# Score masks of five of the eight query blocks made by GpSimd instead of VectorE

## The diff under test

GpSimd makes the masks of query blocks 3 to 7, after it has split x1 into its parts, with its own semaphore; VectorE keeps blocks 0 to 2. In the preparation of the first batch GpSimd makes them as its first work. The loads of the adjacency and VectorE's score tiles wait for the engine that makes the mask. `PREPARED`, the table of semaphore counts, follows (`bias_made=3`, `bias_pooled=5`).

```diff
@@ -54,6 +54,7 @@
 PSLOTS = 3
 BIAS_SLOTS = 4
 BIAS_AHEAD = 2
+VECTOR_BIAS = 3
 TILES = NT * H
 COLUMNS = ("bv", "bq", "bk", "bd", "bri", "brh", "bzi", "bzh", "bni", "bnh")
 ALL_01 = N // 4
@@ -349,8 +350,10 @@
                                  ).then_inc(s[f"recip_in{mh}"], 16)
 
                 def load_adj(n, i):
-                    if up("bias_made", i - 1) > 0:
+                    if 2 <= i < 2 + VECTOR_BIAS:
                         sp.wait_ge(s["bias_made"], up("bias_made", i - 1))
+                    elif up("bias_pooled", i - 1 - VECTOR_BIAS * int(i >= 2)) > 0:
+                        sp.wait_ge(s["bias_pooled"], up("bias_pooled", i - 1 - VECTOR_BIAS * int(i >= 2)))
                     sp.dma_start(adj_n[i % 2][:, :], a["adj"][n, i * P:(i + 1) * P, :]).then_inc(s[f"adjn_in{i % 2}"], 16)
 
                 def load_adjT(n, i):
@@ -1405,9 +1408,12 @@
                         for u in range(done[0], done[0] + count):
                             t, h = ORDER[u]
                             if h == 0:
-                                if not update or t >= BIAS_AHEAD:
+                                if t < VECTOR_BIAS and (not update or t >= BIAS_AHEAD):
                                     make_bias(t)
-                                dve.wait_ge(s["bias_made"], up("bias_made", t + 1))
+                                if t < VECTOR_BIAS:
+                                    dve.wait_ge(s["bias_made"], up("bias_made", t + 1))
+                                else:
+                                    dve.wait_ge(s["bias_pooled"], up("bias_pooled", t + 1 - VECTOR_BIAS))
                             dve.wait_ge(s["score_ps"], up("score_ps", u + 1))
                             slots = SLOTS if update else FIRST_SLOTS
                             if up("exp_made", u - slots + 1) > 0:
@@ -1666,6 +1672,18 @@
 
 
             def gpsimd_program(pool):
+                def make_bias(t):
+
+                    if not prepare:
+                        return
+                    pool.wait_ge(s[f"adjn_in{t % 2}"], up(f"adjn_in{t % 2}", 16 * (t // 2 + 1)))
+                    if t >= BIAS_SLOTS:
+                        pool.wait_ge(s["score_sb"], up("score_sb", LAST_USE[t - BIAS_SLOTS] + 1))
+                    elif update:
+                        pool.wait_ge(s["score_sb"], up("score_sb", 0))
+                    pool.tensor_scalar(bias[t % BIAS_SLOTS][:, :], adj_n[t % 2][:, :], 0.0, NOEDGE,
+                                      ALU.is_equal, ALU.mult).then_inc(s["bias_pooled"], 1)
+
                 def finish(f, b, mh):
 
                     pool.wait_ge(s["mv2_made"], up("mv2_made", 4 * (f + 1)))
@@ -1708,6 +1726,8 @@
                             pool.wait_ge(s["stack_moved11"], up("stack_moved11", PART))
                         pool.tensor_tensor(x1c[:, half, :], rest[:, half, :], upper(rest[:, half, :]), ALU.subtract).then_inc(s["x1c_made"], 1)
                     pool.dma_start(x1_dram[b].rearrange("(t p) d -> p t d", p=P), x1[:, :, :]).then_inc(s["x1_saved"], 16)
+                    for t in range(VECTOR_BIAS, NT):
+                        make_bias(t)
 
                 def scale_x1():
 
@@ -1718,6 +1738,9 @@
 
                 if general:
                     scale_x1()
+                if not update:
+                    for t in range(VECTOR_BIAS, NT):
+                        make_bias(t)
                 if attend:
                     if before:
                         finish(0, b - 1, 1)
```

More of the change, by code:

```diff
@@ L93 @@
 FIRST_FORMER = [max([f for f in range(r) if first_bank(f) == first_bank(r)], default=None) for r in range(TILES + 2)]
[L96 to L100, removed]
+PREPARED = dict(adjn_in0=64, adjn_in1=64, adjt_in0=32, adjt_in1=32, adjt_in2=32, adjt_in3=32, bias_made=3,
+                bias_pooled=5, edge_made=8, excess_exp=1, excess_made=1, exp_made=64, hi_made=8, lo_made=8,
+                more_made=1, more_read=8, proj_ps=8, recsum_made=1, score_ps=64, score_sb=64, shift_moved0=16,
+                shift_moved1=16, shift_out=32, shift_ps=2, shift_rounded=2, shift_sb=2, stack_moved00=192,
+                stack_moved01=192, stack_moved10=384, stack_moved11=192, sum_shifted=1, vals_ps=4, vals_sb=4)
 UPDATED = dict(agg_ps=4, agg_sb=4, att_sb=4, cnt_ps=1, cnt_sum=1, counts_out=16, counts_ps=1, counts_sb=1,
@@ L245, in graph_kernel @@
         names = """full_made setup_in late_in wv_in bias_ps setup_made bo_in xT_in x1_in adjn_in0 adjn_in1 adjt_in0 adjt_in1 adjt_in2 adjt_in3
-            proj_ps hi_made lo_made stack_moved00 stack_moved01 stack_moved10 stack_moved11 vals_ps vals_sb bias_made edge_made more_read
+            proj_ps hi_made lo_made stack_moved00 stack_moved01 stack_moved10 stack_moved11 vals_ps vals_sb bias_made bias_pooled edge_made more_read
             score_ps score_sb exp_made shift_ps shift_sb shift_moved0 shift_moved1 recsum_made shift_rounded excess_made excess_exp sum_shifted
```

## The program it belongs to

```python
q = (x @ Wq + bq).reshape(b, n, H, HD)
k = (x @ Wk + bk).reshape(b, n, H, HD)
v = (x @ Wv + bv).reshape(b, n, H, HD)
scores = jnp.einsum('bnhd,bmhd->bhnm', q, k) * scale
scores = jnp.where((adj == 0)[:, None, :, :], -jnp.inf, scores)
attn = jax.nn.softmax(scores, axis=-1)
h = jnp.einsum('bhnm,bmhd->bnhd', attn, v).reshape(b, n, d) @ Wo + bo
x = layernorm(h + x) * gamma + beta
...
mask = (adj[None] == labels[:, None, None, None])
weight = mask / (jnp.sum(mask, axis=-1, keepdims=True) + EPS)
agg = jnp.einsum('dbmn,bnh->bmdh', weight, hid).reshape(b, n, D * H)
out = relu(agg @ Wd.T + bd)
r = sigmoid(out @ Wri.T + bri + hid @ Wrh.T + brh)
z = sigmoid(out @ Wzi.T + bzi + hid @ Wzh.T + bzh)
n = tanh(out @ Wni.T + bni + r * (hid @ Wnh.T + bnh))
out = layernorm((1.0 - z) * n + z * hid) * gamma1 + beta1
```

## Where the time went without the edit

| | before |
|---|---|
| median of 3 runs | 1908.69 us (1905.04 to 1910.1) |
| profiled execution | 1909.26 us, span 1907.7 us |
| granted TensorE clock, mean | 0.948 |
| TensorE busy | 1771.8 us (93%) |
| VectorE busy | 1627.4 us (85%) |
| ScalarE busy | 1359.3 us (71%) |
| GpSimd busy | 192.0 us (10%) |
| masks on VectorE (L1360) | 64, 0.676 to 1.940 us, median 0.686 |

### Profiler output for the unedited kernel

How to read it: one execution, slowest core, us unless ns; L and a number is a source line. 1 busy time by engine, 2 the same in 40 slices (tenths; PEclk the granted TensorE clock), 3 DMA queues, 4 the chain that set the end, 5 groups by cost and what they waited for, 6 DMA issues and landing times. The chain is left out here.

```text
span 1907.7 us, 21928 instructions
## 1 busy us (share of the span) xinstructions
PE 1771.8 (93%) x7374; PEld 833.8 (44%) x7397; DVE 1627.4 (85%) x2464; ACT 1359.3 (71%) x2005; POOL 192.0 (10%) x160
## 2 busy tenths in 40 slices
PE   7879999899999999899998999999999999989894
PEld 2433454435444354443544344443554335543342
DVE  5898988898899988999888988889889998889722
ACT  2887678875887758876788758887588776887321
POOL 0000021001011020110200101100201102011202
PEclk8759999899998999999998999989999899989997
DMA  6613432234312442033422343124430244210000
GB/s 162 187 61 106 92 121 81 85 94 111 110 46 85 100 127 100 24 112 91 131 88 85 77 99 130 56 74 111 127 98 25 96 94 133 99 40 29 17 18 23
DMA packets 70645, 169.04 MB, mean 89 GB/s; under 512 B 14129, under 2 KB 26482, under 8 KB 70514
## 3 DMA queue, kind: packets, MB, share of 16 engines
q1 hardware_dynamic: 66050, 150.83, 27.4%
q0 software_dynamic: 4480, 16.78, 2.5%
HBM read 99.89 MB, written 17.33 MB: 61 GB/s over the span
## 5 line engine op out<-in xcount | busy, mean ns | idle before, releaser
L1114 ACT ACTIVATE scores<-scores,negmax 128x1024 f32<-128x1024 f32 x480 | 549.0, 1145 | 157.9 <-DVE negmax L1418 155.8
L1373 DVE TENSOR_TENSOR ground<-ground,edge 128x1024 f32<-128x1024 f32 x512 | 595.4, 1218 | 52.7 <-ACT ground L1091 52.6
L1091 ACT ACTIVATE ground<-SP 128x1024 f32<-128x1024 f32 x512 | 497.1, 1026 | 200.5 <-PE SP L659 195.7
L1418 DVE CUSTOM_DVE_ANT_0 scores<-SP,bias 128x1024 f32<-128x1024 f32 x472 | 566.4, 1221 | 57.8 <-PE SP L522 33.2
L659 PE MATMUL SP<-qst,kst 97*128 97x512 f32 x1024 | 381.3, 480 | 6.4 <-ACT ground L1091 2.1
L522 PE MATMUL SP<-kst,qst 96*128 96x512 f32 x896 | 357.7, 495 | 20.2 <-DVE negmax L1418 19.7
L659 PEld LDWEIGHTS SP<-qst,kst 97*128 97x128 f32 x1024 | 177.7, 202 | 254.2 <-ACT ground L1091 204.2
L682 PE MATMUL GP<-ground,vals 128*32 128x512 f32 x2048 | 281.8, 623 | 3.0 <-DVE ground L1373 2.7
L522 PEld LDWEIGHTS SP<-kst,qst 96*128 96x128 f32 x896 | 158.0, 190 | 160.2 <-issue 72.7
L1672 POOL TENSOR_SCALAR small<-mv 128x4 f32<-128x4 f32 x16 | 9.7, 605 | 847.4 <-DVE mv L1299 847.4
L1114 ACT ACTIVATION_READ_ACCUMULATOR scores<-scores,negmax 128x1 f32 x480 | 90.2, 188 | 0.0
(11 more groups left out here) (153 smaller groups left out, 2012.6 us busy)
## 6 DMA issues: line engine op xcount, KB each, us to landing
adj_n<-in_adj SPq DMA_DIRECT2D x64, 512.0 KB, 4.3
turned<-in_adjT SPq DMA_DIRECT2D x32, 512.0 KB, 4.4
kst<-adj_t SPq DMA_DIRECT2D x120, 128.0 KB, 2.4
qst<-scores SPq DMA_DIRECT2D x84, 128.0 KB, 2.4
xT<-in_xT SPq DMA_DIRECT2D x8, 1024.0 KB, 8.0
qst<-final SPq DMA_DIRECT2D x128, 64.0 KB, 2.0
adj_t<-in_adjT SPq DMA_DIRECT2D x16, 512.0 KB, 3.9
x1c<-in_adjT SPq DMA_DIRECT2D x16, 512.0 KB, 3.5
```

The lines of the kernel that those rows point to most:

```text
L1091: act.activation(probs[q % PSLOTS][:, 2 * hp:2 * hp + 2, :], SP[p % 2][:, :].rearrange("p (h n) -> p h n", h=2), ACT.Exp).then_inc(s["prob ...
L1114: act.activation(tile, tile, ACT.Exp, scale=-1.0, bias=negmax[:, h, t:t + 1], accum_out=rowsum[:, h, t:t + 1]).then_inc(s["exp_made"], 1)
L1373: dve.tensor_tensor(tile, tile, bc(edge[:, t, j % NH * HALF:(j % NH + 1) * HALF], [P, 2, HALF]), ALU.min).then_inc(s["prob_masked"], 1)
L1418: dve.tensor_tensor_reduce(out=tile, in0=bank[:, :], in1=bias[t % BIAS_SLOTS][:, :], scale=-1.0, scalar=-NEG_INF, op0=ALU.add, op1=ALU.min ...
```

## A guess before measuring

It took VectorE as the bound around the last two masks and TensorE elsewhere. Of 4.7 us a batch taken off VectorE it counted 1.7 us, 12 us in all, giving 1897 us, range 1885 to 1907.

## Timing with the edit

About level: a run takes 0.43% less time than it did.

The changed kernel takes 1901.17 us (median of 6 runs, 1898.05 to 1902.6) against 1909.96 us for the kernel before (6 runs, 1905.04 to 1911.13). The ratio is 0.9957, with a 95% interval of 0.9944 to 0.9970: a gain of 0.43%, 8.2 us (the two medians lie 8.8 us apart). The profiled executions have spans of 1907.7 and 1900.9 us.

The account below looks back on a forecast made before the run.

Parts of the forecast that it names:

- the gain at 12 us: Score stage, all batches: 1.7 us a batch counted as saved by moving five masks off VectorE, 12 us in all.
- the 36 us taken off VectorE: Five masks a batch: 33 us over seven batches plus 3.4 us in the first preparation, were all on the path.
- masks 6 and 7 fall in a stretch in which VectorE is the bound: Last two masks of a batch: VectorE hardly rests there; moving them frees 2.6 us, of 1.7 us a batch counted.
- 3 to 5 fall where VectorE soon waits again: Masks of blocks 3 to 5: VectorE soon waits again for TensorE or ScalarE, so their saving is off the path.
- a mask takes GpSimd 2.1 us and none comes late: Idle GpSimd: a same-size operation took 2.1 us; each mask's slot comes free over 10 us before first use.
- contention stretches VectorE's edge conversions by up to 1.2 us: GpSimd masks meeting VectorE's edge conversions may stretch them by 1.2 us, mostly where VectorE waits anyway; slower overall: chance 0.09.

## Afterwards

### Why the forecast was right, and which term of it was not

The main cause: in the score stage TensorE's order of work sets the time, so only the part of VectorE's saving that shortens a stop of TensorE stays. The five masks cost VectorE 4 x 0.69 + 1.93 = 4.7 us a batch, and about 0.75 us of that stays. With GpSimd's masks cut to a quarter of their columns, so that VectorE is spared as much and GpSimd has 1.07 instead of 3.63 us of work for each, the kernel took 1902.4 us, no less than the changed kernel's 1901.2 us (1910 us before). So it is not GpSimd's work that keeps the rest of the saving back.

- **The direction and the time.** The forecast was 1897 us, between 1885 and 1907, faster; the kernel took 1901.2 us, ratio 0.9957 (0.9944 to 0.9970). It put the gain at 12 us, and it was 8.2 us. That the time still fell into the range is in part luck: the gain came from other masks than the forecast had said.
- **The forecast said that most of the 36 us taken off VectorE would not shorten the kernel.** This held. VectorE's busy time fell by 29.8 us and the span by 6.8 us; its waits for score matmuls rose from 33.2 to 51.6 us.
- **The forecast said that masks 6 and 7 fall in a stretch in which VectorE is the bound and carry the gain of 1.7 us a batch, while 3 to 5 fall where VectorE soon waits again.** This is the step that failed, in size and in place. What stays is 0.74 us in a typical batch, 0.54 us of it from mask 3 and 0.2 us from mask 5. Mask 7 brings 1.97 us and loses them within four tiles: VectorE then waits 2.43 us for TensorE, which has no pause between 774 and 780 us because it multiplies the gates in front of the next scores. With masks 6 and 7 alone on GpSimd the kernel took 1914.8 us, ratio 1.0023 (1.0014 to 1.0033), so by themselves the two bring nothing; with mask 3 alone it took 1906.1 us, 0.9977 (0.9967 to 0.9988), about half of the gain; with masks 3 to 5 it took 1903.8 us, 0.9965 (0.9952 to 0.9979). What the traces show masks 6 and 7 to add to those three is 0.75 us once, in the preparation of the first batch, and nothing in the seven others. The prediction took a stretch in which VectorE rests little for one in which it is the bound. The row that it needed is TensorE's own wait: 1.05 us before the score matmuls at 716.68 us, right behind mask 3, fell to 0.51 us.
- **The forecast said that a mask takes GpSimd 2.1 us and none comes late.** The duration was wrong, 3.63 us. It did not matter: in the changed kernel VectorE never waits for a mask. From the second batch on each is done 6.0 us or more before its first tile (in the first preparation the earliest is done 0.5 us before), and with masks of 1.07 us the time was the same.
- **The forecast said that contention stretches VectorE's edge conversions by up to 1.2 us, mostly where VectorE waits anyway.** The size and the small cost held for the change, the instruction did not: in each of seven batches one gate operation of VectorE, where mask 6 had stood, took 1.06 instead of 0.69 us, and only in the first preparation one edge conversion took 1.54 us. With shorter GpSimd masks the 0.37 us became a wait for ScalarE. It does not hold for every choice of masks. With masks 6 and 7 alone on GpSimd, VectorE's own mask 5 meets GpSimd's mask 6 and takes 1.52 us in six of seven batches, TensorE then waits 0.88 us, and the kernel is slower than before. In the full change mask 5 itself has left VectorE, and VectorE's instructions beside GpSimd's mask 6 keep their usual times.

The Trainium skill's page "SBUF — State Buffer", section "Who interferes with whom", says that VectorE and GpSimd share a pair of ports, and that in VectorE's two-port modes the one that issues first holds the pair for its whole instruction while the other is blocked. The traces agree in part. The mask of 1.93 us in the kernel before ends at 779.24 us, after the GpSimd instruction that it meets (776.33 to 778.69 us), and with masks 6 and 7 moved VectorE's mask keeps its 0.69 us in the one batch where it starts first. But the mask of 1.52 us ends at 740.44 us, 2.07 us before GpSimd's, so it was not blocked for the whole instruction, and a conversion that was not stretched at all stands in the last section.

### What to carry to other kernels

Price an instruction taken off an engine at the stops of the fullest engine that it shortens, and not at the busy time of the engine it leaves: here TensorE's idle time before score matmuls fell by 4.6 us where VectorE's work fell by 29.8 us. A stretch in which an engine does not rest is no proof that it is the bound; look at what the neighbour in the chain does right after the stretch, since a neighbour without a pause there takes the gain back within a few instructions. When work goes to GpSimd, look at which VectorE instruction runs when its semaphore lets it start: both may wait on the same event, and then they meet in nearly every round (here in six of seven batches).

### What the runs showed of the hardware

A mask (tensor_scalar, int32 to bf16, 128 x 1024) took GpSimd 3.63 us and VectorE 0.69 us. GpSimd's subtractions of the same size, with an f32 tensor and its upper bf16 halves as inputs, took 1.89 us (f32 result) and 2.12 us (bf16 result), so the one-input form with an int32 source was the slower one. A quarter of the columns took 1.07 us, so (3.63 - 1.07) / 768 = 3.3 ns went to each further column.

Not every VectorE conversion that lies inside a GpSimd mask is stretched. These are the timelines of VectorE and of GpSimd in the changed kernel:

```profile
735.73 0.69 DVE L1501 TENSOR_SCALAR edge<-adj_t 128x1024 bf16<-128x1024 int32 x1
736.33 1.22 DVE L1424 CUSTOM_DVE_ANT_0 scores<-SP,bias 128x1024 f32<-128x1024 f32 x1
737.47 0.69 DVE L1501 TENSOR_SCALAR edge<-x1c 128x1024 bf16<-128x1024 int32 x1
```

```profile
735.97 3.93 POOL L1684 TENSOR_SCALAR bias<-adj_n 128x1024 bf16<-128x1024 int32 x1 [8.62 <-DVE negmax L1424]
```

The conversion at 737.47 us lies within the span that the trace gives to the mask (735.97 to 739.90 us) and takes its usual 0.69 us, while with masks 6 and 7 alone on GpSimd the like conversion 3.1 us after the mask's start took 1.43 us. What decides which one is stretched stays open: no run here tries it.
